# Moving the first body's projections ahead of the decay sums, with larger gate copies and a new order of the input loads

### What does this kernel compute?

```python
b = hidden_states @ w_b                      # (4, 512, 32)
a = hidden_states @ w_a                      # (4, 512, 32)
mixed = silu(causal_conv(hidden_states @ w_qkv, conv_w))      # q, k, v
beta = sigmoid(b)
g = -exp(A_log) * softplus(a + dt_bias)
# per head and step t:
state = state * exp(g_t)
delta = (v_t - k_t @ state) * beta_t
state = state + outer(k_t, delta)
out = q_t @ state
```

### Which lines change?

It does five things. The loads start with the gate weights and the first sequence's columns of `x`, and the constants come after head 0's weights. The 32 copies of the gate projection out of PSUM become 4 over 8 tiles each, into banks 4 and 5 instead of 0 and 1. `exp(a_log)` is computed first. The prologue's second half (decay sums, their exponentials, the transposes; betas; the masks `lev`) moves into the lists: on TensorE after body 0's projection 3, on ScalarE after its tap 0, on VectorE after its convolution steps 2 and 5. The wait for the exponentials moves to body 0's `products`. A branch for a turned gate projection is in the code but off (`AB_TURNED = False`); it is left out below, as are the new semaphores.

```diff
+        AB_BANKS = bank[4:6]
 
         def gates_vector(dve):
-            for t in range(TILES):
-                dve.wait_ge(s_abp, 8 * (t // 8 + 1))
-                src = bank[t // 8][:, 64 * (t % 8):64 * (t % 8) + 64].rearrange("p (a h v) -> p a h v", a=2, v=VH)
-                dve.tensor_tensor(by_tile(a_in, t), src[:, 0], vec32[:, 0, :].rearrange("p (h v) -> p h v", v=VH),
-                                  ALU.add).then_inc(s_gates, 1)
-                dve.tensor_copy(by_tile(b_in, t), src[:, 1]).then_inc(s_gates, 1)
+            dve.wait_ge(s_early, EARLY_LOADS)
             dve.tensor_copy(al.rearrange("p (h y v) -> p h y v", y=B * CH, v=VH),
...
+            for j in range(2):
+                dve.wait_ge(s_abp, 8 * (j + 1))
+                src = AB_BANKS[j][:, :].rearrange("p (t a h v) -> p t a h v", t=8, a=2, v=VH)
+                into = [t.rearrange("p (h y v) -> p y h v", y=B * CH, v=VH)[:, 8 * j:8 * j + 8] for t in (a_in, b_in)]
+                dve.tensor_tensor(into[0], src[:, :, 0], vec32[:, 0, :].rearrange("p (h v) -> p h v", v=VH).unsqueeze(1)
+                                  .broadcast_to([P, 8, KH, VH]), ALU.add).then_inc(s_gates, 1)
+                dve.tensor_copy(into[1], src[:, :, 1]).then_inc(s_gates, 1)
...
             dve.scalar_tensor_tensor(gall, e_al, -1.0, ln_a, op0=ALU.mult, op1=ALU.mult).then_inc(s_gates, 1)
+
+        def betas_vector(dve):
             dve.reciprocal(b_den, b_den).then_inc(s_gates, 1)
...
+        def levels_vector(dve):
+            dve.wait_ge(s_const, CONSTS)
+            far = lev[:, 1:, :].rearrange("p i n -> p (i n)")
+            dve.scalar_tensor_tensor(far, far, -1.0, far, op0=ALU.mult, op1=ALU.max).then_inc(s_lev, 1)
+            dve.wait_ge(s_lev, 1)

         def gates_scalar(act):
-            act.wait_ge(s_gates, 2 * TILES + 3)
+            act.wait_ge(s_gates, 1)
+            act.activation(e_al, al, ACT.Exp).then_inc(s_gact, 1)
+            act.wait_ge(s_gates, 6)
             act.activation(e_a, a_abs, ACT.Exp, scale=-1.0).then_inc(s_gact, 1)
+            act.wait_ge(s_gates, 7)
             act.activation(e_b, b_abs, ACT.Exp, scale=-1.0).then_inc(s_gact, 1)
-            act.activation(e_al, al, ACT.Exp).then_inc(s_gact, 1)
...
+        def decays_scalar(act):
+            act.wait_ge(s_gates, 12)
             act.activation(eg_col, gall, ACT.Exp).then_inc(s_gact, 1)
             act.wait_ge(s_cum, 1)
             act.activation(ec_col, bank[2][:, :], ACT.Exp).then_inc(s_gact, 1)
+            act.wait_ge(s_rowz, 1)
+            for i, skip in enumerate((1, 0)):
+                act.wait_ge(s_rowp, i + 1)
+                act.activation(row_t[i][:, :, skip:], bank4(bank[5 + i])[:, :, skip:], ACT.Copy).then_inc(s_row, 1)
             for i, what in enumerate((Q_EG, Q_KEYS, Q_EEND)):
                 act.wait_ge(s_cum, i + 1)
                 act.activation(scalars_of(what), bank[2 + i][:, :].rearrange("p (n x) -> p n x", x=CELLS),
                                ACT.Exp).then_inc(s_gact, 1)
-            act.wait_ge(s_rowz, 1)
-            for i, skip in enumerate((1, 0)):
-                act.wait_ge(s_rowp, i + 1)
-                act.activation(row_t[i][:, :, skip:], bank4(bank[5 + i])[:, :, skip:], ACT.Copy).then_inc(s_row, 1)
...
+        def decays_tensor(pe):
+            pe.wait_ge(s_early, EARLY_LOADS)
+            pe.wait_ge(s_gates, 12)
             for i, m in enumerate((upto, after, ones)):
                 pe.matmul(bank[2 + i][:, :], m, gall, start=True, stop=True).then_inc(s_cum, 1)
...
-            pe.wait_ge(s_gact, GACT)
-            pe.wait_ge(s_row, 2)
-            pe.wait_ge(s_const, CONSTS)
...
+            sp.dma_start(wab[:, :, :], w_ab.rearrange("(t p) n -> p t n", p=P)).then_inc(s_wab, 16)
+            columns(0)
+            sp.dma_start(vec32[:, 1, :], a_log).then_inc(s_early, 16)
+            columns(1)
+            sp.dma_start(vec32[:, 0, :], dt_bias).then_inc(s_early, 16)
+            columns(2)
+            sp.dma_start(tri_sb[:, :, :], tri).then_inc(s_early, 16)
+            columns(3)
...
             weights(0)
-            sp.wait_ge(s_row, 2)
+            for dst, src in (
+                (cw_all[:, :, :], conv_w), (lev[:, :, :], levels16), (identh[:, :], ident16), (expo[:, :], exponents),
+                (gam[:, :], gamma), (iota_sb[:, :], iota8), (rt_w[:, :, :], router_w), (rms_sb[:, :], rms_w),
+            ):
+                sp.dma_start(dst, src).then_inc(s_const, 16)
             for i in range(2):
+                sp.wait_ge(s_row, i + 1)
                 sp.dma_start(rows[i].rearrange("(j p) t -> p j t", p=P), row_t[i]).then_inc(s_rowd, 16)
...
                 elif name == "products":
...
+                    if i == 0 and n == 0:
+                        pe.wait_ge(s_gact, GACT)
+                        pe.wait_ge(s_row, 2)
...
             for name, i, n in rounds(ORDER["tensor"]):
                 run(name, i, n)
+                if n == 0 and (name, i) == ("proj", 3):
+                    decays_tensor(pe)
...
             for name, i, n in rounds(ORDER["scalar"]):
                 run(name, i, n)
+                if n == 0 and (name, i) == ("tap", 0):
+                    decays_scalar(act)
...
-            dve.wait_ge(s_early, EARLY_LOADS)
             gates_vector(dve)
             dve.wait_ge(s_const, CONSTS)
-            far = lev[:, 1:, :].rearrange("p i n -> p (i n)")
-            dve.scalar_tensor_tensor(far, far, -1.0, far, op0=ALU.mult, op1=ALU.max).then_inc(s_lev, 1)
-            dve.wait_ge(s_lev, 1)
...
             for name, i, n in rounds(ORDER["vector"]):
                 run(name, i, n)
+                if n == 0 and (name, i) == ("conv", 2):
+                    betas_vector(dve)
+                if n == 0 and (name, i) == ("conv", 5):
+                    levels_vector(dve)
```

More of the change, by code:

```diff
@@ L27 @@
 TURNED = 2
+AB_TURNED = False
 COLS_OF = (1, 0, 2, 3)
@@ L150, in build_kernel @@
         s_early = sem("s_early")
+        s_wab = sem("s_wab")
+        s_abw = sem("s_abw")
+        s_abs = sem("s_abs")
+        s_abv = sem("s_abv")
         s_xin = [sem(f"s_xin{b}") for b in range(B)]
@@ L247, in build_kernel @@
         CONSTS = 8 * 16
-        EARLY_LOADS = 4 * 16
+        EARLY_LOADS = 3 * 16
         def half(t, h):
@@ L285, in build_kernel @@
         eg_col, ec_col = (gate_buffer(og, i) for i in range(2))
+        ab_T = zs[0:64].rearrange("p i c n -> p (i c n)")
         row_t = [gate_buffer(ogT, i).rearrange("p (j t) -> p j t", t=P) for i in range(2)]
@@ L296, in scalars_of @@
             return sc_all[:, :, what * CELLS:(what + 1) * CELLS]
-        GATES = 2 * TILES + 10
+        GATES = 14
         GACT = 9
+        AB_BANKS = bank[4:6]
         def gates_vector(dve):
-            for t in range(TILES):
-                dve.wait_ge(s_abp, 8 * (t // 8 + 1))
-                src = bank[t // 8][:, 64 * (t % 8):64 * (t % 8) + 64].rearrange("p (a h v) -> p a h v", a=2, v=VH)
-                dve.tensor_tensor(by_tile(a_in, t), src[:, 0], vec32[:, 0, :].rearrange("p (h v) -> p h v", v=VH),
-                                  ALU.add).then_inc(s_gates, 1)
-                dve.tensor_copy(by_tile(b_in, t), src[:, 1]).then_inc(s_gates, 1)
+            dve.wait_ge(s_early, EARLY_LOADS)
             dve.tensor_copy(al.rearrange("p (h y v) -> p h y v", y=B * CH, v=VH),
@@ L310, in gates_vector @@
                             .broadcast_to([P, KH, B * CH, VH])).then_inc(s_gates, 1)
-            dve.wait_ge(s_gates, 2 * TILES + 1)
+            if AB_TURNED:
+                for b in range(1, B, 2):
+                    dve.wait_ge(s_abw, b + 1)
+                    dve.tensor_copy(ab_T[:, b * SEQ:(b + 1) * SEQ], bank[(2, 3, 6, 7)[b]][0:64, :]).then_inc(s_abv, 1)
+            for j in range(2):
[5 more added lines that the diff above has]
+                dve.tensor_copy(into[1], src[:, :, 1]).then_inc(s_gates, 1)
+            dve.wait_ge(s_gates, 5)
             dve.scalar_tensor_tensor(a_abs, a_in, -1.0, a_in, op0=ALU.mult, op1=ALU.max).then_inc(s_gates, 1)
@@ L320, in gates_vector @@
             dve.scalar_tensor_tensor(ln_a, a_in, 0.0, ln_a, op0=ALU.max, op1=ALU.add).then_inc(s_gates, 1)
-            dve.wait_ge(s_gates, 2 * TILES + 7)
+            dve.wait_ge(s_gates, 11)
             dve.scalar_tensor_tensor(gall, e_al, -1.0, ln_a, op0=ALU.mult, op1=ALU.mult).then_inc(s_gates, 1)
+        def betas_vector(dve):
             dve.reciprocal(b_den, b_den).then_inc(s_gates, 1)
-            dve.wait_ge(s_gates, 2 * TILES + 9)
+            dve.wait_ge(s_gates, 13)
             dve.scalar_tensor_tensor(scalars_of(Q_BETA), by_body(b_num), -1.0, by_body(b_den),
@@ L329, in gates_vector @@
             dve.tensor_tensor(scalars_of(Q_KEYS), scalars_of(Q_KEYS), scalars_of(Q_BETA), ALU.mult).then_inc(s_keyg, 1)
-        def gates_scalar(act):
-            act.wait_ge(s_gates, 2 * TILES + 3)
+        def levels_vector(dve):
[3 more added lines that the diff above has]
+            dve.wait_ge(s_lev, 1)
```

(49 more changed lines are left out.)

### What did one profiled run look like?

How to read it: one execution, slowest core, us unless ns; L and a number is a source line. 1 busy time by engine, 2 the same in 40 slices (tenths; PEclk the granted TensorE clock), 3 DMA queues, 4 the chain that set the end, 5 groups by cost and what they waited for, 6 DMA issues and landing times.

```text
span 2391.0 us, 53973 instructions
## 1 busy us (share of the span) xinstructions
PE 2329.1 (97%) x20078; PEld 1788.0 (75%) x20078; DVE 1969.7 (82%) x3452; ACT 1325.5 (55%) x4123; POOL 1175.9 (49%) x1198
## 2 busy tenths in 40 slices
PE   5899999999999999999999999999999999987998
PEld 4677777777777777777777777787777787775665
DVE  4788888888888888888888888888888888864665
ACT  3555566655666555666555666555666555652110
POOL 2555555555555556555555556555556555541000
PEclk8999999999999999999999999999999999998999
DMA  3010010111010110101110101111111100010000
GB/s 136 27 54 37 28 54 28 54 37 51 31 50 32 55 36 29 54 28 54 37 54 28 54 28 55 36 48 34 37 46 37 54 37 28 28 69 18 18 9 18
DMA packets 32099, 98.46 MB, mean 41 GB/s; under 512 B 4320, under 2 KB 9824, under 8 KB 31584
## 3 DMA queue, kind: packets, MB, share of 16 engines
q1 hardware_dynamic: 31840, 95.02, 11.4%
HBM read 92.39 MB, written 2.62 MB: 40 GB/s over the span
## 4 chain that ended last, share of the span: by engine, by line
PE 76%; POOL 11%; issue 8%; DVE 3%; ACT 1%; POOLq 0%; DMA 0%; SPq 0%; DVEq 0%; ACTq 0%
PE bank L868 15%; PE bank L892 8%; PE bank L1005 8%; PE bank L902 4%; PE bank L482 4%; PE bank L963 4%; PE bank L990 4%; PE bank L922 3%; PE bank L912 3%; PE bank L951 3%; PE bank L973 3%; PE bank L989 3%; PE bank L996 2%; PE bank L520 2%; PE bank L928 2%
## 5 line engine op out<-in xcount | busy, mean ns | idle before, releaser
L1123 DVE SCALAR_TENSOR_TENSOR conv<-bank,cw_all,conv 128x511 f32<-128x511 f32 (+2 forms) x768 | 565.6, 743 | 19.1 <-ACT conv L1028 10.0
L868 PE MATMUL bank<-xT,w_kh 128*128 128x512 f32 x1024 | 550.2, 620 | 3.2 <-ACT sqj L1050 2.3
L1159 DVE TENSOR_TENSOR N<-bank,lev 128x512 f16<-128x512 f32 x384 | 261.7, 682 | 165.3 <-PE bank L912 165.3
L796 POOL TENSOR_SCALAR_AFFINE_SELECT mhiT<-m32T 128x512 f16<-128x512 f32 x128 | 78.8, 637 | 494.2 <-DVE m32T L1135 494.2
L1073 ACT ACTIVATE X<-bank 128x512 f16<-128x512 f32 x384 | 227.8, 593 | 163.5 <-PE bank L922 158.1
L1028 ACT ACTIVATE conv<-bank,cw_all 128x512 f32<-128x512 f32 x256 | 175.8, 687 | 208.7 <-PE bank L868 208.7
L1005 PE MATMUL bank<-wo,ogT 128*128 128x256 f32 x1024 | 280.2, 397 | 0.0
L892 PE MATMUL bank<-w_kh,xT 128*128 128x256 f32 x1024 | 271.8, 389 | 0.1
L1069 ACT ACTIVATE zs<-bank 128x512 f32<-128x512 f32 x128 | 76.4, 597 | 289.8 <-PE bank L892 289.8
L922 PEld LDWEIGHTS bank<-N,XT 128*128 128x128 f16 x3072 | 123.2, 98 | 128.6 <-DVE N L1159 109.2
L823 POOL TENSOR_TENSOR ms<-ms,epsq 128x8 f32<-128x8 f32 x64 | 12.7, 198 | 406.6 <-ACT og L1088 406.6
(11 more groups left out here) (159 smaller groups left out, 5609.8 us busy)
## 6 DMA issues: line engine op xcount, KB each, us to landing
egb<-rows SPq DMA_DIRECT2D x64, 512.0 KB, 3.6
ecb<-rows SPq DMA_DIRECT2D x64, 512.0 KB, 3.6
w_kh<-w_heads SPq DMA_DIRECT2D x16, 768.0 KB, 6.0
wo_raw<-w_out SPq DMA_DIRECT2D x16, 256.0 KB, 6.2
xT<-x_cols SPq DMA_DIRECT2D x4, 512.0 KB, 5.9
qT<-x_rows SPq DMA_DIRECT2D x4, 512.0 KB, 3.6
xT<-gate_up SPq DMA_DIRECT2D x1, 2048.0 KB, 8.0
out<-og SPq DMA_DIRECT2D x4, 512.0 KB, 2.9
```

The lines of the kernel that those rows point to most:

```text
L868: mm = pe.matmul(PB[j % 2][:, :], w[:, k, g * P:(g + 1) * P], xT[:, k, b * SEQ:(b + 1) * SEQ], start=(k == 0), stop=(k == KT - 1))
L1123: dve.scalar_tensor_tensor(conv[:, g, m:], PB[j % 2][:, 0:SEQ - m], cw_all[:, head, g * TAPS + 3 - m:g * TAPS + 4 - m], conv[:, g, m:], op ...
L1159: dve.tensor_tensor(blocks(N[:, i], i, 0), packed(IB[1 - i % 2], i), blocks(lev[:, 1 + i:2 + i, :], i, 0).broadcast_to(shape), ALU.mult).t ...
```

### What were the times without the change?

| What | Value |
|---|---|
| time, median of 3 runs | 2391.39 us (2390.34 to 2391.66) |
| the profiled execution's own time | 2392.72 us |
| its span in the trace | 2391.0 us |
| TensorE busy (matmul) | 2329.1 us, 97% |
| VectorE busy | 1969.7 us, 82% |
| ScalarE busy | 1325.5 us, 55% |
| GpSimd busy | 1175.9 us, 49% |
| mean granted TensorE clock | 0.989 |
| chain of waits, share on TensorE | 76% |

### Faster or slower?

About level: a run takes 0.22% less time than it did.

The changed kernel takes 2385.65 us (median of 14 runs, 2383.91 to 2388.35) against 2391.14 us for the kernel before (14 runs beside it, 2390.27 to 2392.80): ratio 0.9978, with a 95% interval of 0.9971 to 0.9985. In a later comparison the same kernel took 2385.39 us (7 runs) against 2392.10 us (24 runs), ratio 0.9974 (0.9963 to 0.9985). So the gain is 5.5 to 6.7 us by medians.

What follows compares the result with a forecast made beforehand. TensorE was taken to bound the kernel from about 110 us on. Gains of 3.3 us up to gall and 2.3 us behind, half of 2 us for the sums (6.6 us together) and small savings gave 2384.6 us, range 2381.0 to 2388.0.

Steps and rivals of the forecast that it cites:

- the gain exceeds 0.2%: Whole kernel: faster by over 0.2%, a time below 2386.6 us, chance 0.77.
- the steady part is bounded by TensorE: From about 110 us on: TensorE busy for all 36.00 us of a 36 us stretch, its work left alone.
- The opposite that was feared: Other phase of the start shifts lower granted clock into steady bodies, ending at 2394 us; slower had chance 0.03.
- The earlier start of the gate projection: Start of the kernel: one load instead of four ahead of x's columns, 1.6 us earlier than 7.23 us.
- The larger copies out of PSUM: Between gate projection and absolute value: two larger copies replace 16 small and one large, gaining 1.2 us.
- The exponential of a_log: Ahead of gall: exp(a_log) leaves the chain, 0.52 us.
- projections, tap and convolution off the chain: Between gall and first silu: they run beside gates and sums, about 9.3 us instead of 11.6 us, gaining 2.3 us.
- The sums' pace: Sums behind gall: with TensorE idling less, up to 2 us more, half of that counted.
- the silu's gain reaches the end whole: From body 0's first silu at 41.23 us on: order is kept, so its whole gain should reach the end.

### Why was the prediction right, and where it missed?

The forecast was 2384.6 us, between 2381.0 and 2388.0 us; measured were 2385.65 us, 5.5 us below the kernel before, where 6.8 us had been forecast. The interval of the ratio, 0.9971 to 0.9985, includes a gain of 0.2%, so that the gain exceeds 0.2%, to which a chance of 0.77 was given, is likely and not proved.

The main cause: the first silu of body 0 starts 7.3 us earlier (33.90 us instead of 41.23 us). Of this 3.0 us are won ahead of gall, the tensor of the decays that starts the sums, and 4.3 us behind it, because the decay sums no longer stand ahead of body 0's projections, tap and convolution, and because TensorE, busy with those projections, idles 1.3 us instead of 8.5 us ahead of the sums. With this reordering alone undone the kernel took 2389.95 us against 2385.39 us, 4.6 us of the 6.7 us that the whole change brought in that comparison.

Point by point:

- That the steady part is bounded by TensorE and stays as it was, is borne out: TensorE is busy without a gap there before and after, and its work between the first and the last body differs by 1 us in 2059. The opposite that was feared, stretches of lower granted clock moving into steady bodies and a time of 2394 us, did not come: the granted clock is 1.00 from 110 to 2110 us before and after.
- The earlier start of the gate projection, put at 1.6 us, was 1.8 us (7.23 to 5.41 us).
- The larger copies out of PSUM, with the copy of a_log moved out of the way, were put at 1.2 us and brought 1.2 us: from the projection's end to the absolute value of a passed 0.8 us instead of 2.05 us.
- The exponential of a_log, put at 0.5 us off the chain, brought nothing, and this step failed: from the absolute value to gall the two kernels take 5.69 and 5.72 us. The exponential did leave the chain, but VectorE was held up by GpSimd, whose six copies of constants now overlap this arithmetic: the absolute value of b took 1.52 us instead of 0.69 us, and in one of two traces another operation 1.25 us instead of 0.42 us. With the copies held back until gall was there, both ran at 0.69 and 0.42 us and the stretch took 4.66 us (the kernel 2384.84 us). That is 1.03 us less than before, twice what the exponential was put at, for the sum left out that ScalarE now starts as soon as a's absolute value is there and no longer waits for b's too: it starts 0.73 us behind VectorE's start on a's, where it was 1.32 us. So the collision cost 1.06 us and swallowed a gain of 1.03 us. The load order is part of it: it sends the constants last, so the copies start at 16.24 us instead of 13.68 us. With the old load order in the changed kernel (2386.19 us) the collision was gone, and gall came only 0.9 us later although the gate projection started 2.0 us later. At gall the new load order is thus worth 0.9 us.
- Behind gall, the forecast was 2.3 us for projections, tap and convolution off the chain. It was 2.4 us: from gall to the silu pass 8.05 us instead of 12.36 us, a gain of 4.3 us, of which 1.9 us are the sums.
- The sums' pace was put down to TensorE's idleness, and half of 2 us was counted. The whole 1.9 us came: 2.81 us instead of 4.69 us. That idleness is the reason was shown by adding four unused products ahead of the sums where the reordering was undone: sums of 5.03 us fell to 2.81 us, and the kernel from 2389.95 to 2387.28 us. The Trainium skill, "TensorE: Matmul & The Clock Gate", section "What's actually happening", says that the throttled state is the default and activity releases it. For the sums these traces agree: they are slow behind 7.4 and 8.5 us of idleness, fast behind 1.3 and 2.1 us. Behind the 13.9 us of gate products TensorE was still slow, as told below.
- That the silu's gain reaches the end whole came out too high by medians: 7.3 us are won at the silu, 5.5 to 6.7 us at the end. The miss is small against the intervals: 7.3 us would be a ratio of 0.9969, just outside the first one (0.9971 to 0.9985) and inside that of the later comparison (0.9963 to 0.9985). One place where such a gain goes was seen: with GpSimd's copies held back the silu came 1.0 us earlier, TensorE was granted 0.64 instead of 0.80 of its clock between 44 and 52 us, and the first masked product of body 0 did not move (53.65 and 53.66 us). Whether this is what takes 1 to 2 us in a typical execution of the changed kernel was not shown, since both its traces are of executions near the low end of its scatter. The mean granted clock over whole executions would fit: 0.9906 on average over 24 of the kernel before, 0.9896 over 7 of the changed kernel beside them, and 0.001 of 2385 us is 2.4 us, an estimate of what such a difference can cost.

So the total came close partly because errors cancelled: too little for the sums, nothing for ScalarE's earlier start, nothing for the collision with GpSimd, and too much for what is kept to the end.

### What carries over to other kernels?

When a prologue is a chain of latencies, put the first body's work into its gaps: it fills the waits, and here it brought TensorE to its fast pace for the serial products behind it. When VectorE is on the chain, look at what GpSimd does in the same microseconds, and after any change of the load order look again, since it moves GpSimd's start too. A profiled execution can lie anywhere within the scatter: take stages from traces and totals from medians.

### What did the hardware show that was not expected?

- VectorE and GpSimd held each other up. In the changed kernel one of VectorE's operations on two inputs from SBUF took 1.52 us beside GpSimd's copy and 0.69 us alone, and GpSimd's scaling of w_out, 1.04 us without overlap, took 1.12 to 1.39 us beside VectorE's work. The Trainium skill, "SBUF — State Buffer", section "Who interferes with whom", calls the ports that the two engines share an exclusive lock and says that a VectorE instruction with two SBUF inputs contends with a GpSimd instruction that reads SBUF. The durations agree: the 0.83 us added are less than one copy of GpSimd (1.04 us), and the delay went away with the overlap.
- The granted clock read 1.00 for the sums in both kernels (1.00 from 29.6 to 34.3 us before and from 26.6 to 29.5 us after), while they took 4.69 and 2.81 us. The spacing of the instructions told the levels (1.2 and 2.4 GHz) apart here and the column did not. Weight loads of the sums before (two of them), then after:

```profile
31.49 0.33 PEld L361 LDWEIGHTS bank<-TT,tri_sb 128*128 128x128 f32 x1 [0.52 <-issue]
32.34 0.33 PEld L361 LDWEIGHTS bank<-TT,tri_sb 128*128 128x128 f32 x1 [0.52 <-issue]
```

```profile
27.19 0.19 PEld L409 LDWEIGHTS bank<-TT,tri_sb 128*128 128x128 f32 x1 [0.24 <-issue]
27.62 0.19 PEld L409 LDWEIGHTS bank<-TT,tri_sb 128*128 128x128 f32 x1 [0.24 <-issue]
```

They start 0.85 us apart before and 0.43 us apart after. That these are the two levels is an inference from this ratio of 2.
- TensorE was still at its slow pace behind 13.9 us of gate products: in the changed kernel body 0's projections, right behind them, took 6.29 us for eight instructions (0.79 us each). In the kernel before the same eight, behind the sums and transposes, took 3.67 us (0.46 us each). With GpSimd's copies held back the eight took 5.20 us: their weight loads start 0.85 us apart up to 21.86 us and 0.43 us apart from 22.52 us on, so the pace rose in their midst. The slow projections cost nothing here, as they end at 25.4 us, ahead of gall.
